# A graph network layer on one core: loads for two supers in one DMA, and three instead of two tiles of every twentieth super fetched row by row

### What does this kernel compute?

```python
def _mlp(h, W, b, gamma, beta):
    h = jax.nn.relu(h @ W + b)
    mu = jnp.mean(h, axis=0)
    var = jnp.mean(jnp.square(h - mu), axis=0)
    return gamma * (h - mu) * jax.lax.rsqrt(var + EPS) + beta
...
node_feat = _mlp(x, W_node, b_node, g_node, beta_node)
edge_feat = _mlp(edge_attr, W_edge, b_edge, g_edge, beta_edge)
message = jnp.concatenate([x[row], x[col], edge_feat], axis=1)     # row = src, col = dst
message = _mlp(message, W_msg, b_msg, g_msg, beta_msg)
agg = jax.ops.segment_sum(message, col, num_segments=N)
return agg + node_feat
...
x = _layernorm(x + gnn(x, ...))
```

### What was edited?

`FT` goes from 2 to 3: the last super of every pass gathers 5 tiles, and 384 of its rows are fetched one by one, 168 by SyncE and 216 by ScalarE (128 each before), at up to 12 rows per step. Attributes and local rows are loaded for two supers in one DMA, into four slots instead of two; the spilled supers now come in neighbouring pairs, and one DMA reads both. The first numbers for `Bw` are read for four supers at a time. `rw`, `sumR` and `sumQ` move into other tiles to make room; ScalarE and VectorE therefore wait for the stores of `tabA` ahead of the edge statistics.

```diff
-SPILLED = (1, 6, 11, 16)
+SPILLED = (2, 3, 12, 13)
...
-FT = 2
-ROW_SPLIT = (0, 64, P)
+FT = 3
+ROW_SPLIT = (0, 56, P)
 FROM = (3, 0)
-ROWS = ((8, 8, 8, 8, 8, 8, 8, 8, 8, 8, 8, 8, 8, 8, 8, 8),
-        (8, 8, 8, 8, 8, 8, 8, 8, 8, 8, 8, 8, 8, 8, 8, 8))
+ROWS = ((12, 8, 12, 8, 12, 8, 12, 8, 12, 8, 12, 8, 12, 8, 12, 8, 8),
+        (12, 12, 12, 12, 12, 12, 12, 12, 12, 12, 12, 12, 12, 12, 12, 12, 12, 12))
...
-        Gs = sb("Gs", [P, TS * C])
+        Gs = sb("Gs", [P, 2, TS * C])
...
-        eaS = sb("eaS", [KZ, 2, SE], BF16)
-        dlB = sb("dlB", [KB, 2, SE], BF16)
+        eaS = sb("eaS", [KZ, 4, SE], BF16)
+        dlB = sb("dlB", [KB, 4, SE], BF16)
...
+        def pair_at(i, m):
+            return (4 + m) // 2 % 2, PER // 4 * i + (4 + m) // 4 + 1, (4 + m) % 4
...
-            def load_ea(s, b):
-                sp.dma_start(eaS[0:KS, b, 0:SE], attrs(s * SE, SE)).then_inc(ea_in[b], 16)
...
+            def load_ea(s, at, n=2):
+                half, _, slot = at
+                sp.dma_start(eaS[0:KS, slot:slot + n, :].rearrange("r b n -> r (b n)"), attrs(s * SE, n * SE))\
+                    .then_inc(ea_in[half], 16)
+
+            def load_dl(s, at, n=2):
+                half, _, slot = at
+                sp.dma_start(dlB[:, slot:slot + n, :].rearrange("w b n -> w (b n)"),
+                             dloc_flat[0:1, bass.ds(s * SE, n * SE)].to_broadcast([KB, n * SE])).then_inc(dl_in[half], 16)
...
             def load_spilled(s):
-                sp.dma_start(Gs[:, :], spill[bass.ds(s, 1), :, :].rearrange("o p n -> (o p) n")).then_inc(gs_in, 16)
+                sp.dma_start(Gs[:, :, :], spill[bass.ds(s, 2), :, :].rearrange("s p n -> p s n")).then_inc(gs_in, 16)
...
                 for u in range(PER):
                     n, b, s = PER * i + 3 + u, (u + 1) % 2, super_at(i, u)
-                    sp.wait_ge(z_done, n - 1)
-                    load_ea(s, b)
-                    sp.wait_ge(oht_done, n - 1)
-                    load_dl(s, b)
+                    if u % 2 == 0:
+                        sp.wait_ge(z_done, n - 2)
+                        load_ea(s, pair_at(i, u))
+                        sp.wait_ge(oht_done, n - 2)
+                        load_dl(s, pair_at(i, u))
                     sp.wait_ge(hmm_done, n - 1)
-                    load_bw(s, b)
-                    if spilled_step(u + 1):
+                    if not spilled_step(u) and ring_step(u) % 4 == 0:
+                        group = firsts(s)
+                    load_bw(s, b, None if spilled_step(u) else group[ring_step(u) % 4])
+                    if spilled_step(u + 1) and u % 2:
                         sp.wait_ge(hpre_done, n - 2)
                         load_spilled(super_at(i, u + 1))
                     fetch_rows(sp, 0, mybir.EngineType.SP, i, u)
...
+            for b in range(4):
+                act.wait_ge(a_out[b], 16 * (QT + (b == 0)))
             for c in range(NCH):
```

More of the change, by code:

```diff
@@ L115, in gnn_kernel @@
         idx = sb("idx", [P, 2], I32)
-        base = sb("base", [1, NS + 1], I32)
+        base = sb("base", [1, NS + 2], I32)[0:1, 1:NS + 2]
         ident = sb("ident", [P, P])
@@ L134, in gnn_kernel @@
         col = sb("col", [C, 16])
-        rw = sb("rw", [C1, 9, C])
-        sumR = sb("sumR", [C, NCH])
-        sumQ = sb("sumQ", [C, NCH])
+        rw = rO[0:C1, 3, SE - 9 * C:SE].rearrange("c (k n) -> c k n", k=9)
+        assert 3 * SE + SE - 9 * C >= NT + TS
+        sumR, sumQ = Hpre[0:C, 0, 0:NCH], Hpre[0:C, 1, 0:NCH]
         nsR = sb("nsR", [C, NQS])
@@ L498, in _, with firsts, load_bw @@
                 sp.wait_ge(spilled[b], 16 * (NE // RS))
-            def load_ea(s, b):
-                sp.dma_start(eaS[0:KS, b, 0:SE], attrs(s * SE, SE)).then_inc(ea_in[b], 16)
[L504 to L509, removed]
+            dloc_flat = dloc_rows.rearrange("(o s) n -> o (s n)", o=1)
+            def load_ea(s, at, n=2):
[6 more added lines that the diff above has]
+                             dloc_flat[0:1, bass.ds(s * SE, n * SE)].to_broadcast([KB, n * SE])).then_inc(dl_in[half], 16)
+            def firsts(s):
+                _, values = nc.values_load_multi_w_load_instructions(
+                    base[0:1, bass.ds(s, 4)], engines=[mybir.EngineType.SP], min_val=0, max_val=N,
+                    skip_runtime_bounds_check_because="dst holds numbers of nodes, N in the padding")
+                return values
+            def load_bw(s, b, first=None):
+                if first is None:
+                    first = sp.value_load(base[0:1, bass.ds(s, 1)], min_val=0, max_val=N)
                 sp.dma_start(Bw[:, b, :], tabB[bass.ds(first * 3, KB), :]).then_inc(bw_in[b], 16)
             def load_spilled(s):
-                sp.dma_start(Gs[:, :], spill[bass.ds(s, 1), :, :].rearrange("o p n -> (o p) n")).then_inc(gs_in, 16)
+                sp.dma_start(Gs[:, :, :], spill[bass.ds(s, 2), :, :].rearrange("s p n -> p s n")).then_inc(gs_in, 16)
             sp.wait_ge(ea_zero_set, 2)
@@ L520, in _ @@
                 sp.wait_ge(b_out[k], 16 * len(range(k, QB, 3)))
+            load_ea(NE, pair_at(0, -3), 1)
+            load_dl(NE, pair_at(0, -3), 1)
+            load_ea(NE + 1, pair_at(0, -2))
+            load_dl(NE + 1, pair_at(0, -2))
             for n in range(3):
[L522 to L527, removed]
                 if n == 2:
@@ L546, in _ @@
                     fetch_rows(sp, 0, mybir.EngineType.SP, i, u)
[L548 to L551, removed]
+            sp.wait_ge(z_done, NS - 2)
+            load_ea(NS, pair_at(NIT, 0), 1)
+            sp.wait_ge(oht_done, NS - 2)
+            load_dl(NS, pair_at(NIT, 0), 1)
             sp.wait_ge(flag_done, 1)
@@ L578, in _ @@
                 sp.wait_ge(y_out[k], 16 * (QT + (k == 0)))
-            sp.wait_ge(ea_in[1], 16 * turn_at(NIT, 0))
-            sp.wait_ge(dl_in[1], 16 * turn_at(NIT, 0))
+            sp.wait_ge(ea_in[0], 16 * pair_at(NIT, 0)[1])
+            sp.wait_ge(dl_in[0], 16 * pair_at(NIT, 0)[1])
         @block.gpsimd
@@ L899, in _, with zmm, xt_tiles @@
             pe.matmul(ps[C:C1, 2, 0:C], col[:, 1:2], w3[:, :], start=True, stop=True).then_inc(const_done, 1)
-            def zmm(s, b, n):
-                pe.wait_ge(ea_in[b], n * 16)
+            def zmm(at):
+                half, n, slot = at
+                pe.wait_ge(ea_in[half], n * 16)
                 for k in range(2):
-                    last = pe.matmul(ps[0:C, k, :], weS[:, :], eaS[:, b, 512 * k:512 * k + 512],
+                    last = pe.matmul(ps[0:C, k, :], weS[:, :], eaS[:, slot, 512 * k:512 * k + 512],
                                      start=True, stop=True)
                 last.then_inc(z_done, 1)
-            def xt_tiles():
+            def xt_tiles(g):
                 for t in range(TS):
-                    last = pe.matmul(ps[0:C, t // 4, (t % 4) * P:(t % 4 + 1) * P], Gs[:, t * C:(t + 1) * C], ident[:, :],
+                    last = pe.matmul(ps[0:C, t // 4, (t % 4) * P:(t % 4 + 1) * P], Gs[:, g, t * C:(t + 1) * C], ident[:, :],
                                      start=True, stop=True)
@@ L938, in _ @@
             pe.wait_ge(ones_set, 2)
-            zmm(0, 0, 1)
+            zmm(pair_at(0, -3))
             pe.wait_ge(relz_done, 1)
-            zmm(1, 1, 1)
+            zmm(pair_at(0, -2))
             hmm(0, 0, 1)
             pe.wait_ge(relz_done, 2)
-            zmm(2, 0, 2)
+            zmm(pair_at(0, -1))
             hmm(1, 1, 1)
@@ L947, in _ @@
             pe.wait_ge(relz_done, 3)
-            zmm(3, 1, 2)
+            zmm(pair_at(0, 0))
             pe.wait_ge(hpre_done, 1)
@@ L957, in _ @@
                         if raw_u:
-                            pe.wait_ge(gs_in, 16 * (super_at(i, u) + 1))
-                            xt_tiles()
+                            pe.wait_ge(gs_in, 16 * (2 * i + SPILLED.index(u) // 2 + 1))
+                            xt_tiles(u % 2)
                             pe.wait_ge(sadd_done, 2 * n - 4)
@@ L962, in _ @@
                             pe.wait_ge(xt_copied, super_at(i, u) + 1)
-                        zmm(n + 1, 1 - b, turn_at(i, u + 1))
+                        zmm(pair_at(i, u + 1))
                         pe.wait_ge(hpre_done, n - 1)
@@ L1134, in _ @@
             step(dve.memset(room[0:C1, LC:NP], 0.0))
+            for b in range(4):
+                dve.wait_ge(a_out[b], 16 * (QT + (b == 0)))
             for c in range(NCH):
@@ L1155, in _, with oht @@
                 step(dve.tensor_copy(ps[:, 6 + b, IW + W:IW + W + 1], iota_p[:, :]))
-            def oht(s, b, n):
-                dve.wait_ge(dl_in[b], n * 16)
-                dve.tensor_tensor(OHT[:, b, :], dlB[:, b, :],
+            def oht(b, at):
+                half, n, slot = at
+                dve.wait_ge(dl_in[half], n * 16)
+                dve.tensor_tensor(OHT[:, b, :], dlB[:, slot, :],
                                   ps[0:KB, 7 - b, IW + W:IW + W + 1].to_broadcast([KB, SE]), ALU.is_equal)\
@@ L1166, in oh, with hpre @@
```

(18 more changed lines are left out.)

### What does the profiler show before the change?

The page is one execution under the profiler, slowest core; times in us unless marked ns, Lnnn a source line. Parts: engine busy times, 40 slices in busy tenths (PEclk is TensorE's granted clock), DMA queues, the critical chain, the costliest instruction groups (busy, mean ns, idle before and its releaser), DMA issues.

```text
span 4076.2 us, 80154 instructions
## 1 busy us (share of the span) xinstructions
PE 3225.1 (79%) x18852; PEld 2716.0 (67%) x18852; DVE 1805.6 (44%) x3397; ACT 1282.1 (31%) x1874; POOL 3033.8 (74%) x3237
## 2 busy tenths in 40 slices
PE   6788888178888878788787888877788777778787
PEld 5452222078887777777777777877777777777776
DVE  3769999233343333333333333333333333333335
ACT  0638998122222222222222222222222222222224
POOL 7777777777777777777777777777777777777774
PEclk9999999988888787787877877778877888887876
DMA  7855555334344344343433434444343444443432
GB/s 219 301 152 145 143 142 143 110 92 99 88 104 100 88 97 99 89 97 90 96 95 93 97 93 97 97 94 97 93 96 90 96 96 94 97 93 96 96 92 63
DMA packets 296579, 444.10 MB, mean 109 GB/s; under 512 B 139682, under 2 KB 149212, under 8 KB 291844
## 3 DMA queue, kind: packets, MB, share of 16 engines
q1 hardware_dynamic: 181805, 250.37, 20.9%
q0 software_dynamic: 101664, 156.36, 19.7%
q10 hardware_dynamic: 12652, 32.64, 3.1%
HBM read 379.74 MB, written 59.30 MB: 108 GB/s over the span
## 4 chain that ended last, share of the span: by engine, by line
POOL 61%; issue 23%; PE 6%; SPq 4%; DMA 2%; DVE 1%; ACTq 1%; ACT 1%; DVEq 0%; POOLq 0%
POOL G L606 61%; PE ps L922 2%; SPq L361 1%; PE ps L933 1%; DMA G<-tabA,idx_all 1%; ACTq L361 1%; PE ps L842 1%; DMA eaS<-pieces 1%; SPq L399 1%; DVE Hpre L1172 1%; PE ps L906 1%; PE ps L1000 0%; SPq L356 0%; PE ps L925 0%; PE ps L924 0%
## 5 line engine op out<-in xcount | busy, mean ns | idle before, releaser
L606 POOL DMA_INDIRECT G<-tabA,idx_all x3113 | 2937.2, 944 | 970.0 <-issue 964.8
L922 PEld LDWEIGHTS ps<-w3p,rO 97*128 97x128 f32 x6448 | 1233.0, 231 | 73.3 <-issue 21.7
L922 PE MATMUL ps<-w3p,rO 97*128 97x96 f32 x6448 | 1264.5, 334 | 0.0
L933 PE MATMUL ps<-HXb 128*97 128x137 f32 x6448 | 1116.3, 341 | 181.1 <-DVE gacc L1199 160.2
L933 PEld LDWEIGHTS ps<-HXb 128*97 128x97 f32 x6448 | 1029.9, 210 | 204.6 <-DVE gacc L1199 181.4
L1172 DVE TENSOR_TENSOR Hpre<-ps,G 128x768 f32<-128x768 f32 x303 | 290.2, 958 | 1424.5 <-DMA G<-tabA,idx_all 1162.8
L735 ACT ACTIVATE rO<-ps 96x1024 f32<-96x1024 f32 x404 | 411.2, 1018 | 1167.0 <-issue 851.2
L742 ACT ACTIVATE HXb<-Hpre 128x768 f32<-128x768 f32 x403 | 341.1, 846 | 1312.1 <-DVE Hpre L1172 1083.9
L925 PE MATMUL ps<-Bw,rO 120*128 120x96 bf16 x3224 | 743.5, 231 | 0.0
L906 PE MATMUL ps<-eaS,weS 96*96 96x512 bf16 x808 | 291.1, 447 | 501.1 <-DMA eaS<-pieces 300.2
L1159 DVE TENSOR_TENSOR rO<-dlB,ps 120x1024 bf16<-120x1024 bf16 x404 | 491.0, 1215 | 155.9 <-DMA dlB<-dloc_rows 155.7
(11 more groups left out here) (134 smaller groups left out, 1076.4 us busy)
## 6 DMA issues: line engine op xcount, KB each, us to landing
dlB<-dloc_rows SPq DMA_DIRECT2D x404, 240.0 KB
G<-tabA,idx_all POOLq DMA_INDIRECT x3113
GX<-tabA ACTq DMA_DIRECT2D x2560, 0.4 KB
GX<-tabA SPq DMA_DIRECT2D x2560, 0.4 KB
spill<-G SPq DMA_DIRECT2D x80, 384.0 KB, 3.6
Gs<-spill SPq DMA_DIRECT2D x80, 384.0 KB
room<-pieces ACTq DMA_DIRECT2D x101, 288.0 KB
eaS<-pieces SPq DMA_DIRECT2D x404, 72.0 KB
```

What stands on the lines that cost most here:

```text
L606: pool.indirect_dma_start(G[:, s % RS, t * C:(t + 1) * C], None, table, bass.IndirectOffsetOnAxis(ap=idx_all[:, s * TS + t:s * TS + t + 1] ...
L922: pe.matmul(o, rE[:, b, t * P:(t + 1) * P], w3p[:, :], start=True, stop=False)
L933: last = pe.matmul(ps[0:C1, 6 + b, 0:HX], HXb[:, b, t, 0:C1], HXb[:, b, t, :], start=(t == 0), stop=(t == TS - 1))
```

### How fast was the old version?

| what | value |
|---|---|
| median of 3 runs | 4080.35 us (4079.96 to 4081.14) |
| profiled execution | 4078.59 us, span 4076.2 us |
| busy share of the span | PE 79%, PEld 67%, DVE 44%, ACT 31%, POOL 74% |
| chain that ended last, by engine | POOL 61%, issue 23%, PE 6%, SPq 4%, DMA 2% |
| POOL busy with gathers, 20 to 150 us | 95.02 us in 100 gathers |
| the same, 2000 to 3000 us | 753.61 us in 799 gathers |
| the last gather in the chain | its instruction starts at 3991.43 us, its transfer at 3993.93 us |

### Faster or slower?

New time over old: 1.0298, so slower.

| kernel | median | ratio to before, 95% interval |
|---|---|---|
| before | 4080.72 us (4079.96 to 4081.14) | |
| changed | 4203.94 us (4188.27 to 4212.97) | 1.0298 [1.0266, 1.033] |

The change makes the kernel slower by 3%. The profiled execution of it has a span of 4198.4 us against 4076.2.

The account below looks back on a forecast made before the run. The prediction took the gathers on GpSimd to bound the kernel, with all else beside that path: 4080.35 - 25.1 = 4055.2 us. It gave 4055 us, 8 times in 10 between 4051 and 4063.

Parts of the forecast that it names:

- The gathers saved: On GpSimd, the last super of each pass gathers five tiles, not six: 20 x 1.255 = 25.1 us less.
- about 63 us of slack per pass: VectorE's 642.8 us of waiting for gathered rows over 10.1 passes, taken as room for the added single rows.
- The price of a row: Added rows per pass: ScalarE 88 at 279 ns, 24.6 us; SyncE 40 at 294 ns, 11.8 us; together 36 us.
- Pairs take away part of the waiting for attributes: Paired, earlier loads should cut part of TensorE's 100.2 us of attribute waits, only making consumers wait longer for gathers.
- The way to the other side: ScalarE's row issues delay its activations, fetched tiles land late: passes of 160 us, end near 4120 us; slower: 0.05.
- Spilled supers in neighbouring pairs: Two spilled supers in a row let consumers fall behind and catch up; a ring of ten supers holds that.

### Why was the prediction wrong?

**The main cause.** The changed kernel is slower because SyncE issues its instructions in order, and a burst of 12 single-row fetches stands right ahead of eight of the ten loads of a pass that bring attributes and local rows for two supers. Loading 12 row numbers (1.0 us), issuing 12 rows (5.2 us), the paired load to its landing (4.1 us) and the matmuls that wait for it close a loop, 16.8 us for two supers in the turn read from the chain; a pass of 20 takes 164.6 us. The gathers, which had set the pace at 157.8, need only 156.3 now. With nothing changed but 8 rows ahead of each paired load and 12 behind it, instead of the reverse, the same kernel takes 4057.5 us, 0.9942 [0.9926, 0.9959] of before; with nine of the ten paired loads issued ahead of the rows, 4057.0 us.

**The gathers saved were right.** The prediction took 25.1 us for 20 gathers at 1.255 us and forecast 4055 us for a kernel that stays bound by its gathers. Where the order in SyncE's queue leaves it so bound, it takes 4057 us. The step that failed is the next.

**That the added rows fit into "about 63 us of slack per pass" was the wrong step.** The prediction read the 642.8 us for which VectorE waited for gathered rows from 2000 to 3600 us (10.1 passes) as room for the other engines. With a quarter of the gathers left out, the kernel before ran its pass in 149.1 us instead of 157.8: the room was 8.7 us. VectorE's wait tells how early this one instruction was ready, not how much later the work ahead of it may come; right behind the gathers stood SyncE's queue with 7.2 us of its own per super with rows, against 7.9 us per super at the gathers' pace. Nor do rows simply use up room: with 12 of them ahead of the paired loads the kernel takes 4203.9 us, with the same rows in the other order 4057.5.

**The price of a row was too low, and the room it was compared with too large.** From the rows' instructions the prediction took 294 ns each on SyncE. In the timeline 8 rows take 3.15 us and 12 take 4.8 to 5.2, 0.39 to 0.43 us per row, since part of the time between instructions is in no record, and the load of the numbers ahead of them adds 0.75 us for 8 and about 1.0 for 12. At 0.41 us on SyncE and 0.37 on ScalarE the 128 added rows come to 49 us per pass instead of 36. Either sum is above the 8.7 us of room, and yet the same rows cost nothing in the other order: adding rows to a slack leaves out what they stand in front of. With the same rows, but attributes and local rows loaded for one super at a time, the kernel took 4088.5 us, 1.0023 [1.0013, 1.0033]; there SyncE's queue has 36% of the chain.

The Trainium skill's page "DMA: Bandwidth & Descriptors" says under "Issuing engines are not separate DMA queues" that the sequencer's time to initiate a DMA is usually small relative to the DMA itself. The trace agrees for the paired attribute load, 0.84 us of the queue against 4.08 us from issue to landing. But in one queue these times add up: 12 rows occupy SyncE for up to 5.2 us, longer than the load behind them takes to land. The section "Latency and other measured facts" of the same page of the Trainium skill gives a `tensor_load` a floor of about 600 ns. The traces differ: a `TENSOR_LOAD` of one number on SyncE took 0.45 us (median of 403 in the kernel before), and one of eight 0.75.

**"Pairs take away part of the waiting for attributes" came out the other way, because of the rows and not of the pairing.** From 2000 to 3600 us TensorE's matmuls waited 100.2 us for attributes before and 250.1 after. For the first super of a pair the load comes no earlier: SyncE gets to it only after the message sums of an earlier super, the window load and the rows. It takes about 4 us to land where a single one took 2.6 to 3, and both supers depend on it. With the pairs kept, but two fetched tiles and 8 rows per step as before, these waits fell to 68.1 us, as the prediction had it (with the new rows and single loads they were 268.6), and the time was 4080.3 us, 1.0003 [0.9993, 1.0012]: neither gain nor loss.

**The way to the other side was half seen.** The prediction named longer runs of row issues and a pass of 160 us, near 4120 us, but on ScalarE and through late fetched tiles, with a chance of 5%. It was SyncE, through the attributes, and 164.6 us per pass. ScalarE's part is there as well, once per pass: in the turn read from the chain 15 us pass from 2040.34 us until its relu starts, with the load of its row numbers (5.75 us to land) and 12 rows. But ScalarE's bursts stayed as they were in both kernels that took 4057 us by another order on SyncE, so they don't make the loss by themselves; what they add to it in the changed kernel was not taken apart.

**Spilled supers in neighbouring pairs did no harm**, as predicted: they too are in both kernels of 4057 us.

**What stays open.** TensorE ran slower in the loop as well. Its granted clock from 2000 to 3000 us was 0.77 instead of 0.80. In one turn of the loop TensorE stood idle for 2.3 us until the attributes landed, and from 2097 to 2101 us, right behind that, the granted clock was 0.50, the lower of its two levels (1.2 GHz): the two weight matmuls of a tile took 0.71 us, against 0.42 ahead of the wait. With the rows exchanged the clock from 2000 to 3000 us was 0.81. So the low clock goes with the wait. An estimate from this turn: a tile takes 0.59 us at the lower level against 0.31 ahead of the wait, so the eight tiles of a super take 2.2 us longer, which is more than the 0.9 us by which the loop (16.5 us on average) exceeds the gathers' 15.6. The fall of the clock may therefore decide whether the loop overtakes the gathers; no run changed the clock alone.

### What carries over to other kernels?

In-order issue queues have no busy share on the page: sum what a queue issues per step, including the gaps between its records, and compare that with the pace of the engine that binds. Put loads that other engines wait for ahead of bulk issues that have time; the order alone was worth 146 us here. To know how much room the engines behind the binding one have, take work from the binding one and measure; their idle time is not that room (63 us of waits were 8.7 us of room).

### What did the hardware show that was not expected?

- A single-row DMA with a computed address comes every 0.41 us on SyncE and every 0.37 on ScalarE (12 rows in 4.51 to 4.80 us, with a longer gap in them), where the records of its three instructions sum to 0.294 and 0.279.
- Loading 8 row numbers into SyncE's registers took 0.75 us, 12 about 1.0, one 0.45.
- One paired attribute load (144 KB) took 3.6 to 4.7 us from issue to landing (on the changed kernel's chain from 2000 to 2330 us), a single one (72 KB) 2.6 to 3.0 (on the chain of the kernel before from 880 to 1160 us).
